# Complex retention: a short GpSimd addition between each two of a group's eight indirect gathers

## The chip, the cores and the metric

The program runs on one core of a Trainium2 chip. The metric is the device time of one execution in microseconds (us). The kernel before took 2213.47 us, the median of three runs that went from 2210.53 to 2215.66 us.

## The reference

The reference is a small language-model tower of depth two over 128 sequences of 128 tokens with 128 features. Cut to what matters here:

```python
h = tok_embedding(x)                              # three gathered rows a token, summed
h = h + retention(layernorm(h))                   # layer 0
h = h + top2_of_8_experts(layernorm(h))           # layer 0: each token goes to two experts
h = h + complex_retention(layernorm(h))           # layer 1: the stage that the change touches
h = h + merged_ffn(layernorm(h))                  # layer 1

def complex_retention(x):                         # 8 heads of 16 features
    q, k, v = xh @ wq, xh @ wk, xh @ wv           # complex
    y = ((q @ k.T) * decay_mask) @ v              # real part
    y = group_norm(y) * gn_scale + gn_bias
    g = real(x @ w1)
    return real((g * sigmoid(g) * y) @ w2)
```

The sum of the two experts' results into `h` is done at the head of the complex retention stage: for each token two rows of the experts' output, which lies in device memory by slot, are gathered, weighted and added.

## The kernel before, in words

Four phases follow one another, each a block with one hand-written stream of instructions an engine: retention (`a_` names), experts (`b_`), complex retention (`c_`), merged feed-forward (`d_`). The activations `h_all` stay in SBUF, [128 positions, 128 sequences, 128 features]. In an execution the complex retention phase lies from about 1279 to 1740 us.

That phase works on 32 groups of 4 sequences (`NG` = 32, `GB` = 4) in a software pipeline: `run_steps` (from line 89) issues, on each engine, steps in which several groups are in flight, each at another point. The first steps are written out, then a hardware loop holds 24 groups, two in one turn, then the last are written out. The order of work inside a step is fixed by the `step` function of each engine. The engines are tied by semaphores alone.

GpSimd's step (from line 1501) has three parts:

- `scale_q` (line 1496) writes `c_q_late` of the group that is three behind;
- `gather` (lines 1469 to 1481) waits until its own positions are copied (`pos_ready`) and until VectorE has used up the rows that it is about to overwrite (`h_ready`). Then `take_pos` (line 1467) copies the next group's positions to `c_cur_pos`, once the gathers that read that half have landed. Then eight indirect DMAs (line 1478) follow, one for each of 4 sequences and 2 experts. Each brings 128 rows of 128 floats from `done` to `c_rows`, and the eight increase one semaphore, `gathered`, by 16 each;
- `scale_k` (line 1489) writes `c_k_early` of the group that is one behind. It waits for `xn_ready` from ScalarE.

VectorE waits for all eight gathers of a group (line 1818), then computes `combine`: four operations at line 1821 and four at line 1828, each with two inputs in SBUF. Statistics of the layer norm follow (lines 1835 to 1850), ScalarE normalises (line 1699), and then `scale_k` and TensorE's transposes can go on. TensorE's `make_state` needs `c_k_early`, and its `values` needs `c_q_late`. After the first group's result is in `h_all`, the SP queue loads the next phase's 4736 KB table `tv` (line 1459).

Of the kernel before, what the change touches and what calls it, by code (L numbers as in the profile page):

```python
# [7 lines left out]
ALU = mybir.AluOpType  # L8
# [6 lines left out]
P = 128  # L15
# [3 lines left out]
GB = 4  # L19
GT = GB * T  # L20
NG = NB // GB
# [67 lines left out]
def run_steps(eng, step, stop, first=FIRST, loop=LOOP, last=LAST):  # L89


    for n in range(first, loop):
        step(Step(n, n % 2, n // 2))
    with eng.Fori(0, (stop - loop) // 2) as j:
        step(Step(j * 2 + loop, 0, j + loop // 2))
        step(Step(j * 2 + loop + 1, 1, j + loop // 2))
    for n in range(stop, last):
        step(Step(n, n % 2, n // 2))
# [17 lines left out]
def over(ap, shape):  # L116
    return ap.to_broadcast(shape)
# [1227 lines left out]
def complex_retention_phase(nc, h_all, w_all, pos_all, done_d, wqk_d, wv_d, w1_d, w2_d, gn_d, decay_d, k_decay_d,  # L1345
# [8 lines left out]
    with ExitStack() as ctx:  # L1354
        def sb(name, shape, dt=F32):
            return ctx.enter_context(nc.sbuf_tensor("c_" + name, shape, dt))

        def sem(name):
            return ctx.enter_context(nc.semaphore("c_" + name))
# [17 lines left out]
        eps = sb("eps", [P, 1])  # L1377
        pair_mask, of_head = blocks[:, 0:32], (blocks[:, 32:33], blocks[:, 33:34])
        cur_pos = sb("cur_pos", [P, 2, GB, 2], U32)
        rows = sb("rows", [P, 2, GB, 2, D])  # L1380
        first_in = sb("first_in", [P, GB, D])
        stats = sb("stats", [P, GB, 6])
# [23 lines left out]

        loaded = sem("loaded")
        prepared = sem("prepared")
        pos_ready = sem("pos_ready")
        gathered = [sem("gathered0"), sem("gathered1")]  # L1410
        first_ready = sem("first_ready")
        h_ready = sem("h_ready")
# [39 lines left out]
        @block.sync  # L1452
        def _(sp):
            for dst, src in ((ident, ident_d), (wqk, wqk_d), (wv, wv_d), (w1, w1_d), (w2, w2_d), (gn, gn_d),
                             (decay, decay_d), (k_decay, k_decay_d), (q_decay, q_decay_d), (blocks, blocks_d)):
                sp.dma_start(dst[:], src).then_inc(loaded, 16)

            sp.wait_ge(h_done, 1)
            sp.dma_start(tv[:], tv_d).then_inc(tv_loaded, 16)

        @block.gpsimd
        def _(pool):
            def take_pos(g):

                if g.is_past(2):
                    pool.wait_ge(gathered[g.par], g.turn * (2 * GB * 16))
                pool.tensor_copy(cur_pos[:, g.par, :, :], pos_all[:, bass.ds(g.n * GB, GB), :]).then_inc(pos_ready, 1)

            def gather(g):

                pool.wait_ge(pos_ready, g.n + 1)
                if g.is_past(2):
                    pool.wait_ge(h_ready, g.n - 1)
                if not (isinstance(g.n, int) and g.n == NG - 1):
                    take_pos(g.after())
                for b in range(GB):
                    for k in range(2):
                        pool.indirect_dma_start(  # L1478
                            out=rows[:, g.par, b, k, :], out_offset=None, in_=done_d,
                            in_offset=bass.IndirectOffsetOnAxis(ap=cur_pos[:, g.par, b, k:k + 1], axis=0),  # L1480
                        ).then_inc(gathered[g.par], 16)

            def scale_k(g):
                pool.wait_ge(xn_ready, g.n + 1)
                if g.is_past(1):
                    pool.wait_ge(state_full, g.n)
                else:
                    pool.wait_ge(loaded, 16 * LOADS)
                pool.tensor_tensor(k_early[:], xn[0:L, g.par, :, :], over(k_decay[0:L].unsqueeze(1), [L, GB, D]),
                                ALU.mult).then_inc(k_early_ready, 1)  # L1490

            def scale_q(g):
                pool.wait_ge(q_ready, g.n * 2 + 2)
                if g.is_past(2):
                    pool.wait_ge(z_full, g.n * 2 - 2)
                pool.tensor_tensor(
                    q_late[:, g.par, :, :, :].rearrange("p c b t -> p (c b) t"),
                    q[:, g.par, :, :, L:T].rearrange("p c b t -> p (c b) t"),
                    over(q_decay[:].unsqueeze(1), [P, 2 * GB, L]), ALU.mult).then_inc(q_late_ready, 1)

            def step(s):
                if g := s.at(-3):
                    scale_q(g)
                if g := s.at(0):
                    gather(g)
                if g := s.at(-1):
                    scale_k(g)

            take_pos(Group(0, 0, 0))
            run_steps(pool, step, NG - 2, C_FIRST, C_LOOP, C_LAST)  # L1510

# [1434 lines left out]
def build(nc, a, out):  # L2946

    sent = nc.dram_tensor("sent", (LIST * E + SPARE_ROWS, D), F32, kind="Internal").ap()
    done = nc.dram_tensor("done", (BIG * TILE + SMALLS * SMALL, D), F32, kind="Internal").ap()
    b2_rows = nc.dram_tensor("b2_rows", (2, SEQS, D), F32, kind="Internal").ap()  # L2950
    ident = a["tabs_c"][:, 2 * P:3 * P]
    with ExitStack() as ctx:
        tv_loaded = ctx.enter_context(nc.semaphore("tv_loaded"))

        tv = ctx.enter_context(nc.sbuf_tensor("tv", [P, BLOCKS, P], F32))
        h_all = ctx.enter_context(nc.sbuf_tensor("h_all", [P, NB, D], F32))
        with ExitStack() as routed:
            w_all = routed.enter_context(nc.sbuf_tensor("w_all", [P, NB, 2], F32))
            pos_all = routed.enter_context(nc.sbuf_tensor("pos_all", [P, NB, 2], U32))
            routing = (routed.enter_context(nc.sbuf_tensor("slots", [P, 2, P], I32)),  # L2960
                       routed.enter_context(nc.sbuf_tensor("list_end", [P, E], I32)),
                       routed.enter_context(nc.sbuf_tensor("moves", [P, 2, 2, E], F32)),
                       routed.enter_context(nc.sbuf_tensor("ident_b", [P, P], F32)))
            retention_phase(nc, h_all, w_all, pos_all, routing, sent, a["ids"].bitcast(U32), a["table"], a["wq"],
                            a["wqs"], a["wkkv"], a["gn_w"], a["gn_b"], a["tabs"], a["tabs_c"], a["gate_w"],
                            a["gate_c"], a["slot_c"])
            experts_phase(nc, pos_all, routing, sent, done, a["pack"])
            complex_retention_phase(nc, h_all, w_all, pos_all, done, a["c_qk"], a["c_v"], a["c_w1"], a["c_w2"],
                                    a["c_gn"], a["c_decay"], a["c_k_decay"], a["c_q_decay"], a["c_blocks"], ident, tv, a["tv"],
                                    tv_loaded)  # L2970
        merged_phase(nc, h_all, out, tv, tv_loaded, a["rows9"], a["coef"], a["gfc1"], a["gfc1_b"], a["gfc2"], a["gfc2_b"],
                     a["diag"], ident, b2_rows)
# [48 lines left out]
```

## Time and profile before

| | us |
|---|---|
| median of three runs | 2213.47 |
| the profiled execution's own time | 2211.51 |
| its span | 2209.8 |
| TensorE busy, whole span | 1972.0 (89%) |
| VectorE busy | 1469.3 (66%) |
| ScalarE busy | 1340.2 (61%) |
| GpSimd busy | 1067.4 (48%) |
| the 256 gathers of line 1478, busy | 244.3, mean 954 ns |
| idle time just before those gathers | 77.1 |

Busy shares over the whole span mix four phases. What one phase is limited by has to be read from stretches inside it. Idle time that stands as "issue" is time in which the engine waited for nothing that the profile shows.

### The profile page before, as it was taken

To read this page: it belongs to the slowest core of one execution; us is meant where nothing else is said; L and a number is where in the kernel's file an instruction comes from. 1 tells how busy PE (TensorE), PEld (TensorE's weight loads), DVE (VectorE), ACT (ScalarE), POOL (GpSimd) and SP (SyncE) were. 2 spreads that over 40 slices of the span, in tenths; PEclk is the share of its full clock that TensorE was granted. 3 is DMA by queue.
4 is the path that set the end of the run, shared out by engine and by line. 5 is a ranking of instruction groups with operands and counts; after the bars stand their busy time and mean duration, and the time that the engine had idled before them with its cause. 6 is when DMAs were issued, how large, how long until landed. Compare 5 with 4: busy or idle time off the path is not lost. (4 is left out here: it accounts for less than half of the span.)

```text
span 2209.8 us, 56983 instructions
## 1 busy us (share of the span) xinstructions
PE 1972.0 (89%) x19420; PEld 1467.4 (66%) x19420; DVE 1469.3 (66%) x4270; ACT 1340.2 (61%) x2844; POOL 1067.4 (48%) x1133
## 2 busy tenths in 40 slices
PE   5988888878788599999999958999999799999997
PEld 2554454545455377777777736777777499999997
DVE  3877787878778422222322247999999578888877
ACT  3766565655656222222222237998999588998885
POOL 3577676666666670000000067777776023333334
PEclk8999999999999699999999969999999799999999
DMA  2122122121211255555555523111111011111111
GB/s 74 54 63 65 52 59 59 53 64 55 63 52 40 86 165 165 161 158 160 157 163 162 159 69 127 42 39 39 42 40 31 6 30 40 40 40 47 42 45 35
DMA packets 101867, 168.12 MB, mean 76 GB/s; under 512 B 19714, under 2 KB 50699, under 8 KB 101620
## 3 DMA queue, kind: packets, MB, share of 16 engines
q1 hardware_dynamic: 70900, 87.99, 14.5%
q0 software_dynamic: 30848, 78.56, 11.9%
q8 instruction: 73, 1.20, 0.2%
q14 instruction: 46, 0.38, 0.1%
HBM read 121.45 MB, written 45.02 MB: 75 GB/s over the span
## 5 line engine op out<-in xcount | busy, mean ns | idle before, releaser
L1304 DVE TENSOR_SCALAR b_hT<-b_hbank,b_w 128x512 f32<-128x512 f32 (+1 forms) x156 | 105.8, 678 | 367.7 <-PE b_hbank L1248 367.6
L348 POOL DMA_INDIRECT sent<-a_xn_mid,a_pos_cur x256 | 250.0, 977 | 173.2 <-ACT a_z L629 70.9
L1278 ACT ACTIVATE b_hT<-b_hbank,b_w 128x512 f32<-128x512 f32 (+1 forms) x156 | 98.2, 630 | 322.8 <-PE b_hbank L1248 322.8
L1478 POOL DMA_INDIRECT c_rows<-done,c_cur_pos x256 | 244.3, 954 | 77.1 <-issue 77.1
L1258 PE MATMUL b_bank<-b_w,b_hT 128*128 128x128 f32 x2160 | 254.2, 275 | 2.0 <-DVE b_hT L1304 2.0
L1258 PEld LDWEIGHTS b_bank<-b_w,b_hT 128*128 128x128 f32 x2160 | 247.5, 192 | 2.3 <-DVE b_hT L1304 2.2
L1248 PE MATMUL b_hbank<-b_xT,b_w 128*128 128x512 f32 (+1 forms) x624 | 247.2, 539 | 0.8 <-DMA b_w<-pack_dram 0.8
L1224 POOL DMA_DIRECT2D done<-b_y x78 | 42.3, 542 | 424.0 <-DVE b_y L1312 405.9
L1248 PEld LDWEIGHTS b_hbank<-b_xT,b_w 128*128 128x128 f32 x624 | 113.4, 192 | 87.8 <-issue 83.2
L333 POOL DMA_INDIRECT a_rows<-table_dram,a_cur_ids x128 | 149.4, 1167 | 34.8 <-issue 34.8
L1857 DVE TENSOR_TENSOR c_masked<-c_bank,c_decay 128x512 f32<-128x512 f32 x256 | 162.6, 678 | 5.3 <-PE c_bank L1586 5.1
L2552 ACT ACTIVATE d_wm<-d_bank 128x448 f32<-128x448 f32 (+1 forms) x160 | 147.0, 1089 | 25.9 <-PE d_bank L2278 25.5
L2731 DVE COPY d_wm<-d_bank 128x448 f32<-128x448 f32 (+1 forms) x160 | 144.0, 1044 | 21.3 <-PE d_bank L2278 21.3
L760 DVE TENSOR_TENSOR a_masked<-a_scores,a_tabs 128x1024 f32<-128x1024 f32 x128 | 153.3, 1219 | 3.9 <-PE a_scores L490 2.5
L2278 PE MATMUL d_bank<-d_g_diag,tv 64*128 64x112 f32 (+1 forms) x2368 | 144.7, 277 | 6.6 <-ACT d_wm L2552 4.8
L2278 PEld LDWEIGHTS d_bank<-d_g_diag,tv 64*128 64x128 f32 x2368 | 137.9, 190 | 12.7 <-ACT d_wm L2552 6.1
L2188 POOL TENSOR_TENSOR d_res<-d_res,d_b_all 128x512 f32<-128x512 f32 x32 | 40.6, 1269 | 207.8 <-ACT d_res L2571 207.8
L2303 PE MATMUL d_bank<-d_wm,d_hT 128*128 128x128 f32 x1024 | 135.3, 277 | 0.3
L2287 PE MATMUL d_bank<-d_xT,d_wm 128*128 128x128 f32 x1024 | 135.4, 277 | 0.0
L2287 PEld LDWEIGHTS d_bank<-d_xT,d_wm 128*128 128x128 f32 x1024 | 124.7, 192 | 8.4 <-issue 6.7
L2303 PEld LDWEIGHTS d_bank<-d_wm,d_hT 128*128 128x128 f32 x1024 | 124.2, 192 | 5.8 <-issue 3.8
L415 PE MATMUL a_bank<-a_rows,a_tabs_c 128*128 128x512 f32 x64 | 45.5, 799 | 91.3 <-DMA a_rows<-table_dram,a_cur_ids 90.5
(256 smaller groups left out, 4521.8 us busy)
## 6 DMA issues: line engine op xcount, KB each, us to landing
b_w<-pack_dram SPq DMA_DIRECT2D x78, 258.0 KB, 2.7
b_w<-pack_dram SPq DMA_DIRECT2D x78, 256.0 KB, 2.8
b_x<-sent SPq DMA_DIRECT2D x57, 256.0 KB, 2.7
done<-b_y POOLq DMA_DIRECT2D x57, 256.0 KB, 2.3
d_b_all<-b_rows SPq DMA_DIRECT2D x32, 256.0 KB, 3.5
out_dram<-h_all SPq DMA_DIRECT2D x32, 256.0 KB, 2.3
b_b<-pack_dram SPq DMA_DIRECT2D x78, 64.0 KB, 1.9
tv<-tv_dram SPq DMA_DIRECT2D x1, 4736.0 KB, 15.6
```

The source lines that it names most:

```text
L333: pool.indirect_dma_start(out=rows[:, p, b, :], out_offset=None, in_=table_d, in_offset=bass.IndirectOffsetOnAxis(ap=cur_ids[:, p * GB + b ...
L348: pool.indirect_dma_start(out=sent_d, out_offset=bass.IndirectOffsetOnAxis(ap=pos_cur[:, g.par, b, k:k + 1], axis=0), in_=xn_mid[:, g.par, ...
L760: v.tensor_tensor(masked[:, p, 2 * i:2 * i + 2, :, :, :].rearrange("p r b a t -> p (r b a) t"), score_banks[i][:].rearrange("p r (x t) -> ...
L1248: nc.tensor.matmul(h_bank[c][:, 0:s.rows], w[:, s.par, c * P:(c + 1) * P], xT[:, 0:s.rows], start=True, stop=True).then_inc(h_full, 1)
L1258: m = nc.tensor.matmul(y_bank[s.par][:, j * D:(j + 1) * D], hT[:, c, j * P:(j + 1) * P], w[:, s.par, W2 + c * D:W2 + (c + 1) * D], start=( ...
L1478: pool.indirect_dma_start(out=rows[:, g.par, b, k, :], out_offset=None, in_=done_d, in_offset=bass.IndirectOffsetOnAxis(ap=cur_pos[:, g.pa ...
L1857: v.tensor_tensor(masked[:, p, r, :, :, :, :].rearrange("p i c k t -> p (i c k) t"), score_bank[r][:].rearrange("p (x t) -> p x t", t=L), ...
L2278: m = nc.tensor.matmul(banks[who][:, at:at + n], tv[half, blocks[j], :], g_diag[half, 0:cols[j], :], start=True, stop=True)
L2287: m = nc.tensor.matmul(banks[who][:, j * T:(j + 1) * T], wm[:, s, 0, c * P:(c + 1) * P], xT[:, q.par, s, :], start=True, stop=True)
L2303: m = nc.tensor.matmul(bank[:, (s % GB) * D:(s % GB + 1) * D], hT[:, s % AHEAD, c, :], wm[:, s, 1, c * D:(c + 1) * D], start=(c == 0), sto ...
L2552: nc.scalar.activation(wm[:, :, half, at:at + n].rearrange("p s f -> p f s"), bank[:, 0:n * SEQS].rearrange("p (f s) -> p f s", s=SEQS), A ...
L2731: v.tensor_copy(wm[:, :, half, at:at + n].rearrange("p s f -> p f s"), bank[:, 0:n * SEQS].rearrange("p (f s) -> p f s", s=SEQS)).then_inc ...
```

## The change

`pos_ready` becomes `gather_step`, which counts eight steps a group: one for the copy of the positions and seven for additions. Ahead of every gather but a group's first, `space_out` waits for the previous count of that semaphore (for the first one this is the copy of the next group's positions, where there is one, for the others the previous addition) and issues one `tensor_tensor` addition on GpSimd of 128 partitions x 192 floats, `w_all` + `w_all`, into a tile `spacer` that nothing reads. So 7 additions a group and 224 in all are new. No gather, and no work of another engine, is changed.

```diff
+        spacer = sb("spacer", [P, 192])
-        pos_ready = sem("pos_ready")
+        gather_step = sem("gather_step")
...
+            w_part = w_all[:].rearrange("p b k -> p (b k)")[:, 0:192]
...
-                pool.tensor_copy(cur_pos[:, g.par, :, :], pos_all[:, bass.ds(g.n * GB, GB), :]).then_inc(pos_ready, 1)
+                pool.tensor_copy(cur_pos[:, g.par, :, :], pos_all[:, bass.ds(g.n * GB, GB), :]).then_inc(gather_step, 1)
...
-                pool.wait_ge(pos_ready, g.n + 1)
+                pool.wait_ge(gather_step, g.n * (2 * GB) + 1)
...
                 for b in range(GB):
                     for k in range(2):
+                        if b or k:
+                            space_out(g, b * 2 + k)
                         pool.indirect_dma_start(
...
+            def space_out(g, i):
+
+                taken = 1 if isinstance(g.n, int) and g.n == NG - 1 else 2
+                pool.wait_ge(gather_step, g.n * (2 * GB) + (taken + i - 1))
+                pool.tensor_tensor(spacer[:], w_part, w_part, ALU.add).then_inc(gather_step, 1)
```

On GpSimd, in the hardware loop, one group stands like this before (from the scaling of `c_q_late` to that of `c_k_early`):

```order
L1496 TENSOR_TENSOR c_q_late<-c_q,c_q_decay 128x512
L1471 REGISTER_ALU
L1466 ISA
L1467 ISA
L1467 COPY c_cur_pos<-pos_all 128x8
L1478 DMA c_rows<-done,c_cur_pos 128x128 x8
L1489 TENSOR_TENSOR c_k_early<-c_xn,c_k_decay 64x512
```

The eight gathers stand in a row, with nothing between them.

The same place on GpSimd now, down to the third gather:

```order
L1507 TENSOR_TENSOR c_q_late<-c_q,c_q_decay 128x512
L1474 ISA
L1469 ISA
L1470 ISA
L1470 COPY c_cur_pos<-pos_all 128x8
L1483 DMA c_rows<-done,c_cur_pos 128x128
L1491 REGISTER_ALU
L1492 TENSOR_TENSOR c_spacer<-w_all 128x192
L1483 DMA c_rows<-done,c_cur_pos 128x128
L1491 REGISTER_ALU
L1492 TENSOR_TENSOR c_spacer<-w_all 128x192
L1483 DMA c_rows<-done,c_cur_pos 128x128
```

The last three rows come five times more before `c_k_early`. The register operation computes the count that the addition waits for; it is there in the loop alone.

On GpSimd at the head of the phase, groups 0 and 1, before:

```order
L1461 UNCONDITIONAL_BRANCH
L1467 COPY c_cur_pos<-pos_all 128x8 x2
L1478 DMA c_rows<-done,c_cur_pos 128x128 x8
L1467 COPY c_cur_pos<-pos_all 128x8
L1478 DMA c_rows<-done,c_cur_pos 128x128 x8
L1489 TENSOR_TENSOR c_k_early<-c_xn,c_k_decay 64x512
```

Here sixteen gathers stand behind one another with only a copy of positions between the eighth and the ninth.

The same place on GpSimd now, down to the third gather of group 0:

```order
L1462 UNCONDITIONAL_BRANCH
L1470 COPY c_cur_pos<-pos_all 128x8 x2
L1483 DMA c_rows<-done,c_cur_pos 128x128
L1492 TENSOR_TENSOR c_spacer<-w_all 128x192
L1483 DMA c_rows<-done,c_cur_pos 128x128
L1492 TENSOR_TENSOR c_spacer<-w_all 128x192
L1483 DMA c_rows<-done,c_cur_pos 128x128
```

The additions stand in these groups as in all others, without the register operations.

## Rows read from the trace of the kernel before

**Rows 1.** Page, part 1: busy us, share, instructions of each engine, whole span.
```profile
PE 1972.0 (89%) x19420; PEld 1467.4 (66%) x19420; DVE 1469.3 (66%) x4270; ACT 1340.2 (61%) x2844; POOL 1067.4 (48%) x1133
```

**Rows 2.** Busy time by stretch, two of them inside the complex retention phase.
```profile
core 0: us, PE busy (x) PEld busy (x) DVE busy (x) ACT busy (x) POOL busy (x), PEclk, DMA share, GB/s
1400.00:1500.00 100.00, 98.12 (x1779) 70.64 (x1781) 92.59 (x250) 89.97 (x167) 78.88 (x86) 1.00 0.16 40
1500.00:1600.00 100.00, 98.64 (x1786) 71.44 (x1783) 93.57 (x247) 91.01 (x172) 79.81 (x86) 1.00 0.15 40
```

**Rows 3.** Timeline, one GpSimd step: start, duration, what [idle before <- releaser].
```profile
1502.24 1.26 POOL L1489 TENSOR_TENSOR c_k_early<-c_xn,c_k_decay 64x512 f32<-64x512 f32 x1 [0.40 <-ACT c_xn L1699]
1503.47 1.27 POOL L1496 TENSOR_TENSOR c_q_late<-c_q,c_q_decay 128x512 f32<-128x512 f32 x1
1504.69 0.25 POOL L1467 COPY c_cur_pos<-pos_all 128x8 uint32 x1
1505.10 1.01 POOL L1478 DMA_INDIRECT c_rows<-done,c_cur_pos  x1 [0.16 <-issue]
1506.42 0.94 POOL L1478 DMA_INDIRECT c_rows<-done,c_cur_pos  x1 [0.30 <-issue]
...
1513.91 0.94 POOL L1478 DMA_INDIRECT c_rows<-done,c_cur_pos  x1 [0.30 <-issue]
1515.14 1.27 POOL L1489 TENSOR_TENSOR c_k_early<-c_xn,c_k_decay 64x512 f32<-64x512 f32 x1 [0.29 <-ACT c_xn L1699]
```

**Rows 4.** Waits of GpSimd, 1280 to 1700 us: total us, times, longest.
```profile
POOL c_rows L1478 <- issue: 77.1, 256, 1.6
POOL c_k_early L1489 <- ACT c_xn L1699: 8.0, 21, 1.0
POOL c_cur_pos L1467 <- DMA c_rows<-done,c_cur_pos: 7.5, 3, 5.3
```

**Rows 5.** Single GpSimd operations by tile: ns min/median/max, first and last start.
```profile
L2179 POOL TENSOR_TENSOR d_g_diag<-d_g,d_diag x8: 373/374/376, 1767.0 to 2144.9; 128x112 f32<-128x112 f32 x8
...
L1218 POOL TENSOR_TENSOR b_pos_f<-b_pos_f,b_moved x16: 721/724/729, 783.8 to 818.3; 128x256 f32<-128x256 f32 x16
...
L1478 POOL DMA_INDIRECT c_rows<-done,c_cur_pos x256: 940/944/1077, 1280.1 to 1695.6; - x128
```

**Rows 6.** Timeline, GpSimd in the first phase: indirect, compute, copy, indirect.
```profile
414.72 0.97 POOL L348 DMA_INDIRECT sent<-a_xn_mid,a_pos_cur  x1 [0.30 <-issue]
415.71 1.28 POOL L374 TENSOR_TENSOR a_qx<-a_qa,a_qb 128x512 f32<-128x512 f32 x1
416.91 0.20 POOL L319 COPY a_cur_ids<-a_ids 128x4 uint32 x1
417.27 1.01 POOL L333 DMA_INDIRECT a_rows<-table_dram,a_cur_ids  x1 [0.16 <-issue]
```

**Rows 7.** Timeline, VectorE and ScalarE beside the step of rows 3.
```profile
1504.01 1.68 DVE L1821 SCALAR_TENSOR_TENSOR c_first_in<-c_rows,w_all,h_all 128x128 f32<-128x128 f32 x4
1505.84 1.17 DVE L1828 SCALAR_TENSOR_TENSOR h_all<-c_rows,w_all,c_first_in 128x128 f32 x4 [0.15 <-DVE c_first_in L1821]
...
1513.43 1.64 ACT L1699 ACTIVATE c_xn<-h_all,c_shift,c_rstd 128x128 f32 x4
```

**Rows 8.** Timeline around the load of the next phase's table.
```profile
1351.48 0.33 SPq L1459 DMA_DIRECT2D tv<-tv_dram  x1
...
1360.38 0.24 POOL L1467 COPY c_cur_pos<-pos_all 128x8 uint32 x1 [5.30 <-DMA c_rows<-done,c_cur_pos]
```

**Rows 9.** Timeline, the last gather and the last combine.
```profile
1695.64 0.94 POOL L1478 DMA_INDIRECT c_rows<-done,c_cur_pos  x1 [0.30 <-issue]
...
1698.78 1.76 DVE L1821 SCALAR_TENSOR_TENSOR c_first_in<-c_rows,w_all,h_all 128x128 f32<-128x128 f32 x4
```

**Rows 10.** Busy time by stretch in the first phase, columns as in rows 2.
```profile
444.00:448.00 4.00, 0.00 (x0) 0.00 (x0) 0.74 (x2) 1.88 (x4) 3.52 (x5) 0.96 0.53 148
448.00:452.00 4.00, 3.96 (x6) 1.70 (x6) 1.98 (x3) 0.63 (x1) 2.37 (x3) 0.61 0.10 33
```

## The prediction

> **What bounds the kernel now.** I read the page first: over the whole span GpSimd is busy 48% and TensorE 89% [rows 1]. That average says nothing of the phase that is changed, so I went on to busy time by stretch inside it. From 1400 to 1600 us TensorE shows 98%, VectorE 93%, ScalarE 90% and GpSimd 79 to 80%, at the full granted clock of 1.00, the 2.4 GHz level [rows 2]. The reader is to see two things. Four engines are close to their limits at once. And GpSimd's 79% is too low a reading: the timeline of one step shows its gathers 1.25 us apart, 0.94 of it busy and 0.30 "issue" [rows 3]. In such a gap GpSimd waits for no one, and before all 256 gathers it comes to 77.1 us [rows 4]. So the gap belongs to the cost of a gather.
>
> With it the step adds up so. From the start of `c_k_early` to `c_q_late` 1.23, from there to the copy 1.22, from the copy to the first gather 0.41, from the first gather to the second 1.32, from the second to the eighth 7.49 (six times 1.25), and from the eighth to the next `c_k_early` 1.23: 12.90 us in all [rows 3]. Only the last 0.29 of it, before `c_k_early`, is a wait for ScalarE's `c_xn`. GpSimd is thus free for 0.3 of 12.9 us, 2%. Over the whole stretch of gathers its waits for others sum to 8.0 us before `c_k_early` in 21 steps and 7.5 us before the copy of positions in 3 steps [rows 4]. What is added to GpSimd's step beyond that lengthens the step.
>
> **The change part by part.** It removes nothing. It adds 7 additions in each of 32 groups, 224 in all, each with a wait, and a semaphore under another name.
>
> *The length of one addition.* No GpSimd addition of 192 columns stands in the trace. The nearest rows are 128x112 at 374 ns and 128x256 at 724 ns [rows 5]. On the line between them, 2.43 ns a column, 192 columns take 374 + 80 x 2.43 = 568 ns. I take 0.57 us; the two rows are the bounds.
>
> *What it costs between two gathers.* The first phase shows the sequence indirect DMA, computation, copy, indirect DMA: the computation starts 0.02 us after the DMA's end (414.72 + 0.97 = 415.69, then 415.71), and the DMA behind the copy starts 0.16 us after it [rows 6]. The same 0.16 stands behind the copy in rows 3, where the following gather takes 1.01 us and not 0.94. So from gather to gather there will be 1.01 + 0.02 + 0.57 + 0.16 = 1.76 us instead of 1.25. The gap of 0.30 goes, one of 0.18 comes, the gather grows by 0.07. The first interval already has the 1.01 (1.32 us), which would make the mean rise over a group slightly smaller, so I take 0.50 us an addition: 224 x 0.50 = 112 us. The bounds: with the short row and a gather that stays at 0.94, 0.37 + 0.18 - 0.30 = 0.25 us, or 56 us; with the long row and 1.01, 0.72 + 0.18 - 0.30 + 0.07 = 0.67 us, or 150 us. A gain by the gathers' getting shorter is a rival below; nothing in the 256 durations, 940 ns at least and 944 at the median [rows 5], supports it.
>
> *The waits and the register operations.* The additions wait for a count that GpSimd itself gave, one gather (about 1 us) earlier, or for the copy, also a gather earlier. I cost these at nothing, since the gather ahead covers them; without that cover a semaphore's way would come on top of each. A computation behind an indirect DMA starts 0.02 us after it [rows 6], so nothing else is charged.
>
> *What hides the added time.* The waits of GpSimd for `c_xn`, 8.0 us, are used up first. Before `c_k_early` the rest of the pipeline has 11.1 us from the combine's start to the end of `c_xn` (1504.01 to 1515.07) [rows 7], and the rows of the last group were used 2.2 us after their last gather's end (1696.58 to 1698.78) [rows 9]. That is 13.3 us from a group's last gather to its `c_xn`, and GpSimd will take 12.6 + 7 x 0.50 = 16.1 us for the same way round. So the wait goes and GpSimd alone sets the step, with 2.8 us to spare for the others.
>
> *The load of `tv`.* The copy of positions waited 5.3 us behind it [rows 8]. It is triggered by VectorE about 10 us after a combine, so it will meet GpSimd at another gather of the group. It may cost nothing (a gain of 5.3) or some 3 us more. I leave it as it is.
>
> *The read ports.* When the combine began at 1504.01, while `c_q_late` ran until 1504.74, its four operations took 1.68 us; the next four, beside a gather, took 1.17 [rows 7]. The first four waited, about 0.5 us, for GpSimd's computation. The additions also read SBUF and follow in just that stretch: the second four of the combine will meet the first addition. I take one addition a group held back by half of one combine operation (1.17 / 4 / 2 = 0.15 us): 32 x 0.15 = 5 us; nothing at the one end, two additions held by a whole operation, 0.29 x 2 x 32 = 19 us, at the other. The Trainium skill, "SBUF — State Buffer", section "Who interferes with whom", says that a VectorE operation with two SBUF inputs contends with a GpSimd operation that reads SBUF, and that the one that issues second is blocked until the first ends. The 1.68 us row agrees. By that rule VectorE's loss would be hidden in its free 3 us, and only GpSimd's own blocked additions count.
>
> *The tail.* Behind the last gather nothing is added. The rest of the pipeline has no backlog there any more, so I take off 1 us.
>
> The sum: 112 - 8 + 5 - 1 = 108 us. The profiled execution took 2211.5 us, 2 us below the median of the runs shown, which is inside their spread. 2211.5 + 108 = 2319.5; for the tv load's likelier side I take 1.5 off and say 2318 us.
>
> **The rivals.**
>
> *The additions vanish in the shadow of the gathers.* The Trainium skill, "Perfetto Trace Analysis", section "DMA Instruction — SWDGE (GPSIMD)", says that two of GpSimd's eight processors write an indirect DMA's descriptors, and each processor has its own queue; six would be free for the addition. As a mechanism of this kernel, the step would stay at 12.9 us and the time at 2212. Against it: in rows 6 the two indirect DMAs lie 2.55 us apart instead of 1.27 (0.97 + 0.30) with 1.48 us of computation and copy between them. Only 0.2 us was hidden. A partial cover is a case of its own: with 0.25 us an addition, 56 - 8 = 48 us and 2260.
>
> *Spaced gathers get cheaper, and the kernel faster.* The 0.94 us could hold a wait for the descriptors of the gather before. From the point at which a gather falls under 1.25 - 0.75 = 0.50 us, GpSimd's step would shrink. The place where it could be gained is small, since TensorE is at 98% and VectorE at 93% there: only the first two groups, where GpSimd runs alone, at some 2 us each, so 2207 us. Against it: the gather behind a copy, the spaced one of today, takes 1.01 us [rows 3].
>
> *TensorE's clock falls and the chain grows.* TensorE will have about 3 us without work in each step. In the first phase 4 us without any (444 to 448) were followed by 4 us at a granted clock of 0.61, between the levels of 1.2 and 2.4 GHz [rows 10]. Some 3 us at the low level add 1.5 us to a step's matmuls; that is within the 2.8 us to spare. If the whole chain grows by 1 us more than is free, some 30 steps cost 30 us more: 2348 us.
>
> **How the numbers follow.** My forecast (GpSimd sets the step, 0.40 to 0.60 us an addition, 2295 to 2340) has 0.78; the partial cover 0.07; the full cover 0.04; faster 0.03; the clock and the chain 0.08. The range: with 0.41 us an addition, 92 - 8 = 84 us and 2295; with 0.57 us, 128 - 8 + 5 = 125 us and 2336. It is 2293 to 2338, which leaves about 2 in 10 outside. A change below 0.2% (4.4 us) can't be told from none here. Faster has 0.03, the same 0.05 (the full cover, and a little for effects that cancel), slower 0.92.
>
> **What would show it.** In the profile of the changed kernel: 224 additions of about 0.57 us; gathers about 1.75 us apart, and their "issue" gap 0.16; GpSimd's step at 16.1 us instead of 12.9, without waits for `c_xn`; GpSimd busy about 90% in a stretch inside the phase, TensorE, VectorE and ScalarE down to about 80, 75 and 73%; VectorE waiting for `c_rows` in nearly every step. The other phases keep their lengths. I would be wrong if the gathers stay 1.25 us apart with the additions between them, if `c_k_early` still waits for `c_xn`, or if the gathers' own durations change.

## The result and the profile after

The changed kernel takes 2299.47 us (median of 8 runs, 2296.85 to 2307.66), the kernel before 2213.2 us beside it (median of 8 runs, 2210.53 to 2215.66). The ratio is 1.0395, with a 95% interval of 1.038 to 1.041: 86 us slower. The forecast was 2318 us in a range of 2293 to 2338. The profiled execution took 2297.32 us, 85.8 us more than the profiled one before.

The first row is the page of the changed kernel, part 1; the other two are the additions and gathers of the phase as groups of instructions (line, what, count | busy us, mean ns | idle before and its releaser):

```profile
PE 1986.2 (87%) x19420; PEld 1479.6 (64%) x19420; DVE 1490.2 (65%) x4270; ACT 1340.6 (58%) x2844; POOL 1190.1 (52%) x1357
...
L1483 POOL DMA_INDIRECT c_rows<-done,c_cur_pos x256 | 249.1, 973 | 44.0 <-issue 40.2 <-POOL c_spacer L1492 3.8
L1492 POOL TENSOR_TENSOR c_spacer<-w_all 128x192 f32<-128x192 f32 x224 | 116.1, 518 | 4.3
```

GpSimd's busy time rises by 122.7 us, and 224 additions of 518 ns are 116.1 of it. Its idle time before the gathers falls from 77.1 to 44.0 us. The gathers themselves take 973 ns on average instead of 954.

Busy time by stretch of the changed kernel, to be held against [rows 2]:

```profile
1400.00:1500.00 100.00, 85.91 (x1474) 62.65 (x1475) 82.83 (x212) 76.31 (x144) 90.77 (x117) 0.95 0.14 36
1500.00:1600.00 100.00, 85.25 (x1451) 61.76 (x1455) 79.65 (x200) 75.16 (x141) 89.91 (x115) 0.97 0.13 33
```

GpSimd has gone from 79 to 90%, TensorE from 98 to 85, VectorE from 93 to about 81, ScalarE from 90 to about 76. One engine leads now; before, TensorE, VectorE and ScalarE stood at 90% or more and GpSimd at 79.

The timeline of one GpSimd step of the changed kernel, the counterpart of [rows 3]:

```profile
1534.66 1.28 POOL L1500 TENSOR_TENSOR c_k_early<-c_xn,c_k_decay 64x512 f32<-64x512 f32 x1
1535.89 1.28 POOL L1507 TENSOR_TENSOR c_q_late<-c_q,c_q_decay 128x512 f32<-128x512 f32 x1
1537.11 0.27 POOL L1470 COPY c_cur_pos<-pos_all 128x8 uint32 x1
1537.54 1.02 POOL L1483 DMA_INDIRECT c_rows<-done,c_cur_pos  x1 [0.16 <-issue]
1538.57 0.51 POOL L1492 TENSOR_TENSOR c_spacer<-w_all 128x192 f32<-128x192 f32 x1
1539.25 0.97 POOL L1483 DMA_INDIRECT c_rows<-done,c_cur_pos  x1 [0.16 <-issue]
1540.24 0.51 POOL L1492 TENSOR_TENSOR c_spacer<-w_all 128x192 f32<-128x192 f32 x1
1540.91 0.97 POOL L1483 DMA_INDIRECT c_rows<-done,c_cur_pos  x1 [0.16 <-issue]
...
1550.20 1.28 POOL L1500 TENSOR_TENSOR c_k_early<-c_xn,c_k_decay 64x512 f32<-64x512 f32 x1
```

The step is 15.54 us (1534.66 to 1550.20), against 12.90. From one gather to the next it is 1.66 us (1539.25 to 1540.91), against 1.25: 0.97 + 0.02 + 0.51 + 0.16. No wait stands before `c_k_early` any more. And in GpSimd's and VectorE's waits over the whole phase:

```profile
DVE c_first_in L1832 <- DMA c_rows<-done,c_cur_pos: 93.1, 32, 10.4
...
POOL c_cur_pos L1470 <- DMA c_rows<-done,c_cur_pos: 9.3, 3, 7.1
```

VectorE now waits for gathered rows in all 32 groups; in the kernel before it did so in 8, for 27.4 us in all. This is what it looks like when the engine that gathers sets the step.

### The profile page after: what moved, and what is told of

Same layout as the page of the kernel before. It is cut to its first block and busy times, and to the rows that moved or that the text cites. A ratio compares the mean times of both kernels' runs of the same rounds, so it can differ in the third digit from the quotient of the medians.

```text
span 2295.3 us, 57363 instructions
## 1 busy us (share of the span) xinstructions
PE 1986.2 (87%) x19420; PEld 1479.6 (64%) x19420; DVE 1490.2 (65%) x4270; ACT 1340.6 (58%) x2844; POOL 1190.1 (52%) x1357
## 5 line engine op out<-in xcount | busy, mean ns | idle before, releaser
L1483 POOL DMA_INDIRECT c_rows<-done,c_cur_pos x256 | 249.1, 973 | 44.0 <-issue 40.2
L2742 DVE COPY d_wm<-d_bank 128x448 f32<-128x448 f32 (+1 forms) x160 | 145.4, 1060 | 20.8 <-PE d_bank L2289 20.8
```

What stands on the lines that cost most here:

```text
L1483: pool.indirect_dma_start(out=rows[:, g.par, b, k, :], out_offset=None, in_=done_d, in_offset=bass.IndirectOffsetOnAxis(ap=cur_pos[:, g.pa ...
L2742: v.tensor_copy(wm[:, :, half, at:at + n].rearrange("p s f -> p f s"), bank[:, 0:n * SEQS].rearrange("p (f s) -> p f s", s=SEQS)).then_inc ...
```

## The experiments

Twelve kernels were run. The first five change the additions, the sixth asks what held the kernel before, and the last six take up what the traces showed beside that: the load of the next phase's table, and the place of `c_q_late`.

### Additions of 8 columns

```diff
-                pool.tensor_tensor(spacer[:], w_part, w_part, ALU.add)
+                pool.tensor_tensor(spacer[:, 0:8], w_part[:, 0:8], w_part[:, 0:8], ALU.add)
```

> The kernel after with each of the 224 additions cut from 192 to 8 columns, waits and places kept. Theory (GpSimd sets the step, and an addition costs its own length less the 0.12 us by which the gap between gathers shrinks): an addition of some 0.10 us, gathers 0.97 + 0.02 + 0.10 + 0.16 = 1.25 us apart as before, GpSimd's step back near 12.9 us, 2210 to 2222 us. Rival (the break costs by itself, through the wait and the gather's new start, whatever the addition's length): at least 0.2 us each stays, 2255 us or more.

Measured: 2231.08 us, ratio 1.0087 (1.0070 to 1.0104), 18.8 us above the kernel before. It lies between the two expectations. The timeline shows why:

```profile
1528.52 0.21 POOL L1492 TENSOR_TENSOR c_spacer<-w_all 128x8 f32<-128x8 f32 x1
1528.89 0.97 POOL L1483 DMA_INDIRECT c_rows<-done,c_cur_pos  x1 [0.16 <-issue]
1529.88 0.20 POOL L1492 TENSOR_TENSOR c_spacer<-w_all 128x8 f32<-128x8 f32 x1
1530.24 0.96 POOL L1483 DMA_INDIRECT c_rows<-done,c_cur_pos  x1 [0.16 <-issue]
```

An addition of 8 columns takes 0.21 us, not 0.10: about 0.2 us of an addition do not depend on its columns. Gathers are 1.35 us apart, 0.10 more than before, and 224 x 0.10 = 22 us. The 8 us of waits for `c_xn` are used up first (no such wait is left while gathers are issued), which leaves 14. The two profiled executions differ by 16 us (2227.45 against 2211.51), the medians by 19; the few us between I did not follow. So the break itself costs about what the addition's own length and the gaps add up to, far from the rival's 0.2 us each, but the shortest addition is long enough to cost.

### Additions of 256 columns

```diff
-            w_part = w_all[:].rearrange("p b k -> p (b k)")[:, 0:192]
+            w_part = w_all[:].rearrange("p b k -> p (b k)")[:, 0:256]
```

> The kernel after with additions of 256 columns and not 192. Theory: an addition takes between 0.66 us (192 columns took 0.515, 512 take 1.27, on the line between) and 0.72 us (the in-place row of 256 before), so 0.15 to 0.21 us more each, 224 of them, all on the path: 34 to 46 us on top of 2299, so 2333 to 2346. Rival (part of an addition is hidden): less than 25 us more.

Measured: 2323.19 us, ratio 1.0502 (1.0482 to 1.0522), 23.7 us above the changed kernel. By the total alone the rival would have won. The lengths say otherwise:

```profile
L1492 POOL TENSOR_TENSOR c_spacer<-w_all x224: 618/622/739, 1286.0 to 1808.5; 128x256 f32<-128x256 f32 x112
```

An addition grew from 0.515 to 0.622 us only, and 224 x 0.107 = 24.0 us. All of the growth is in the time, nothing is hidden. My price for the longer addition was wrong, not the step's bound, and the rival's mark, less than 25 us, could not tell the two apart.

### The same additions behind the eighth gather

```diff
-                        if b or k:
-                            space_out(g, b * 2 + k)
                         pool.indirect_dma_start(
...
                         ).then_inc(gathered[g.par], 16)
+                for i in range(1, 2 * GB):
+                    space_out(g, i)
```

> The kernel after with the same seven additions all behind the group's eighth gather and not between the gathers. Theory (amount counts, not place): gathers 1.25 us apart again; seven additions add 7 x 0.48 = 3.3 us if each starts as the one before ends, which makes a step of 15.9 us and 2311; but each now waits for the one just before it with nothing to cover the semaphore's way, for which I expect another 0.1 to 0.2 us each, so 2325 to 2355. Rival (the additions between gathers disturb the gathers, and the amount of work is not what costs): 2290 or less.

Measured: 2326.7 us, ratio 1.051 (1.0492 to 1.0527), 27 us above the changed kernel and 114 us above the one before. So the rival, that the place between the gathers is what costs, is out: between the gathers the additions are cheaper than behind them.

```profile
1526.86 4.03 POOL L1492 TENSOR_TENSOR c_spacer<-w_all 128x192 f32<-128x192 f32 x7
1530.85 1.31 POOL L1500 TENSOR_TENSOR c_k_early<-c_xn,c_k_decay 64x512 f32<-64x512 f32 x1
...
1547.55 1.31 POOL L1500 TENSOR_TENSOR c_k_early<-c_xn,c_k_decay 64x512 f32<-64x512 f32 x1
```

Seven additions take 4.03 us, from start to start 0.59 ((4.03 - 0.51) / 6) though one is 0.51 long: about 0.08 us lie between the end of one and the start of the next, which waits for it. I had expected 0.1 to 0.2. Between gathers the same wait was covered. The gathers' gaps of 0.30 stay as well. The step is 16.7 us. That would be 37 us over 32 groups more than the changed kernel; the copies' waits for gathers are 6.7 us shorter in this run (2.6 against 9.3 us), which leaves 30. The two profiled executions differ by 30.4 us (2327.68 against 2297.32).

### Seven different additions

```diff
-                pool.tensor_tensor(spacer[:], w_part, w_part, ALU.add)
+                n, x, y = {1: (8, 0, 0), 2: (64, 0, 0), 3: (112, 0, 0), 4: (192, 0, 0),
+                           5: (192, 0, 64), 6: (256, 0, 0), 7: (128, 0, 128)}[i]
+                pool.tensor_tensor(spacer[:, 0:n], w_part[:, x:x + n], w_part[:, y:y + n], ALU.add)
```

> The kernel after with a different addition in each of a group's seven gaps: 8, 64, 112 and 192 columns with the same operand twice, 192 columns with two operands that are 64 columns apart, 256 columns with the same operand twice, 128 columns with two operands that are 128 columns apart. It asks why 192 columns took 0.515 us and not the 0.568 us interpolated from rows of 112 and 256 columns. Theory (those two rows have another form, one broadcast and one in place, and a plain addition is a line of 2.36 ns a column and 0.06 us through 192 and 512 columns): 0.08, 0.21, 0.33, 0.515, 0.515, 0.67 and 0.36 us. Rival (the same operand twice is read once and is cheaper): 192 columns with two operands take 0.57 us or more, against 0.515 with one. The gathers behind all of them take 0.97 us and start 0.16 us after the addition. Time by the sum of the lengths, 2.67 us against 3.6 in the kernel after: some 28 us below it, 2271.

Measured: 2280.05 us in one run, against 2271 expected. The first six additions of one group, in the order of the table:

```profile
1530.18 0.21 POOL L1493 TENSOR_TENSOR c_spacer<-w_all 128x8 f32<-128x8 f32 x1
...
1531.53 0.31 POOL L1493 TENSOR_TENSOR c_spacer<-w_all 128x64 f32<-128x64 f32 x1
...
1532.99 0.38 POOL L1493 TENSOR_TENSOR c_spacer<-w_all 128x112 f32<-128x112 f32 x1
...
1534.51 0.51 POOL L1493 TENSOR_TENSOR c_spacer<-w_all 128x192 f32<-128x192 f32 x1
...
1536.16 0.60 POOL L1493 TENSOR_TENSOR c_spacer<-w_all 128x192 f32<-128x192 f32 x1
...
1537.90 0.62 POOL L1493 TENSOR_TENSOR c_spacer<-w_all 128x256 f32<-128x256 f32 x1
```

With the same operand twice the lengths lie on 0.20 us plus 1.65 ns a column. So the theory's line, which gave 8 columns 0.08 us, is out. The rival holds: 192 columns take 0.60 us when the second operand lies elsewhere, 0.51 when it is the first one again.

### Which two operands are dear

```diff
+                x, y = {1: (w_part[:, 0:192], w_part[:, 0:192]), 2: (w_part[:, 0:192], w_part[:, 0:192]),
+                        3: (w_part[:, 0:192], w_part[:, 1:193]), 4: (w_part[:, 0:192], w_part[:, 32:224]),
+                        5: (w_part[:, 0:192], w_part[:, 64:256]), 6: (w_part[:, 0:192], d[:, 0:192]),
+                        7: (d[:, 0:192], d[:, 0:192])}[i]
```

> The kernel after with 192 columns in each of the seven gaps and other operands: gaps 1 and 2 the same operand twice, 3 two operands one column apart, 4 32 apart, 5 64 apart, 6 two tiles (from the fifth group on), 7 one tile other than w_all twice (from the fifth group on). It asks why two operands 64 columns apart took 0.61 us and the same twice 0.515. Theory (the same operand twice is cheaper than two of any kind): 0.51, 0.51, 0.60, 0.60, 0.60, 0.60, 0.51 us, so about 0.35 us more a group and some 11 us over the kernel after, 2310 us. Rival (only some distances are dear, as with memory banks): the gaps 3, 4 and 6 differ among themselves.

Measured: 2308.84 us in one run.

```profile
1523.93 0.51 POOL L1498 TENSOR_TENSOR c_spacer<-c_decay 128x192 f32<-128x192 f32 x1
...
1532.81 0.51 POOL L1498 TENSOR_TENSOR c_spacer<-w_all 128x192 f32<-128x192 f32 x1
...
1534.47 0.60 POOL L1498 TENSOR_TENSOR c_spacer<-w_all 128x192 f32<-128x192 f32 x1
1536.21 0.61 POOL L1498 TENSOR_TENSOR c_spacer<-w_all 128x192 f32<-128x192 f32 x1
...
1537.96 0.61 POOL L1498 TENSOR_TENSOR c_spacer<-w_all,c_decay 128x192 f32<-128x192 f32 x1
```

The first row is gap 7 of the group before, another tile read twice: 0.51. The second row is gap 3, two operands one column apart: 0.51 us, as cheap as the same operand. The third and fourth are 32 and 64 columns apart, the fifth is two tiles: 0.60, 0.61 and 0.61. So neither expectation holds fully: gap 3 is not dear, as the theory had it, and among the dear ones the distance makes no difference. What is dear is a second operand that is not the same or the neighbouring data; where between 1 and 32 columns the price comes in was not tried.

### Half the gathers

```diff
-                    for k in range(2):
+                    for k in range(1):
                         pool.indirect_dma_start(
```

> The kernel before with four gathers a group and not eight: the second expert's rows are not gathered (the first's are used in their place), all else is kept. GpSimd's step shrinks by 5 us of its 12.6. Theory (in the kernel before GpSimd and the other engines were at their limits together, 12.6 and 12.9 us): the step stays between 12.3 and 12.9 us, and the time falls by the two first groups (10 us) and part of the wait at the table load, to 2185 to 2203 us. Rival (GpSimd alone held the step in the kernel before, and the others would go faster): a step under 12 us and less than 2180 us.

This kernel also makes the waits for gathered rows count four gathers, and `combine` uses the first expert's rows twice. It leaves out the second expert's rows, so it computes another sum.

Measured: 2194.1 us, ratio 0.992 (0.9896 to 0.9944), 17 us below the kernel before.

```profile
1511.26 1.27 POOL L1489 TENSOR_TENSOR c_k_early<-c_xn,c_k_decay 64x512 f32<-64x512 f32 x1 [5.39 <-ACT c_xn L1699]
...
1524.15 1.27 POOL L1489 TENSOR_TENSOR c_k_early<-c_xn,c_k_decay 64x512 f32<-64x512 f32 x1 [5.26 <-ACT c_xn L1699]
```

The step is 12.89 us, as before (12.90), though GpSimd now waits 5.3 us in each. (In both kernels the loop's steps alternate between 12.9 and 13.0 us.) So in the kernel before the other engines held the step at 12.9 us, and GpSimd, at 12.6, was only just under them. So cheaper gathers could not have shortened the step, and of what is added to GpSimd only the first 0.3 us a step is free. The gain comes from outside the steady steps. The two profiled spans differ by 18.9 us: 8.3 from the first copy of positions to the first `c_k_early` (22.9 us before, 14.6 now), where I had put 10; 7.1 in the steps, nearly all of it in the two behind the table's load (18.3 and 14.0 us before, 12.9 and 12.9 now); 2.1 already ahead of the phase and 1.4 behind its last `c_k_early`.

### The table loaded late

```diff
-            sp.wait_ge(h_done, 1)
+            sp.wait_ge(h_done, NG - 2)
```

> The kernel before with one edit: the 4736 KB table of the next phase is loaded after the 30th group's result and not after the first's, when no gather is left. Theory (the load held up gathers, so that GpSimd stood 5.3 us and TensorE's clock fell behind it): 4 to 9 us faster than the kernel before, 2204 to 2209 us. Rival (the pipeline catches the stall up, or the late load holds up the next phase's small loads near 1742 us): within 2 us of the kernel before, or slower.

Measured: 2204.31 us, ratio 0.9966 (0.9954 to 0.9978), 7 us faster than the kernel before, as the theory had it. GpSimd's copies wait 2.0 us for gathers and not 7.5. The same stretch in the kernel before (first row) and with the late load (second):

```profile
1340.00:1370.00 30.00, 24.66 (x405) 17.70 (x403) 20.83 (x59) 22.81 (x43) 19.81 (x22) 0.89 0.53 196
```

```profile
1340.00:1370.00 30.00, 29.82 (x510) 21.34 (x508) 28.97 (x74) 27.66 (x53) 24.90 (x27) 1.00 0.15 42
```

With the load, VectorE is busy for 20.8 of 30 us and the granted clock is 0.89; without, 29.0 us and 1.00, the 2.4 GHz level.

### `c_q_late` behind the first gather

```diff
             def gather(g, late):
...
                         if late and b * 2 + k == 1:
                             scale_q(late)
                         pool.indirect_dma_start(
```

> The kernel before with the scaling of c_q_late moved from ahead of the copy of positions to between a group's first and second gather, nothing added. Theory (a computation between two gathers trades the 0.30 us gap for 0.02 + 0.16 us, but other engines hold the step too): GpSimd's step is about 0.1 us shorter, its wait for c_xn longer by as much, and the time within 3 us of the kernel before. Rival (place itself matters, the gather behind a computation is dearer, or c_q_late comes too late for TensorE): 10 us slower or more.

Measured: 2233.81 us, ratio 1.0105 (1.0083 to 1.0126), 22 us slower with nothing added. GpSimd's step shows 0.16 us behind the moved operation, as behind an addition. VectorE shows the cost:

```profile
1512.00 2.85 DVE L1823 SCALAR_TENSOR_TENSOR c_first_in<-c_rows,w_all,h_all 128x128 f32<-128x128 f32 x4
...
1512.83 1.28 POOL L1498 TENSOR_TENSOR c_q_late<-c_q,c_q_decay 128x512 f32<-128x512 f32 x1
1514.27 0.99 POOL L1480 DMA_INDIRECT c_rows<-done,c_cur_pos  x1 [0.16 <-issue]
```

The combine's first four operations take 2.85 us against 1.68 in [rows 7]. The second of the four, taken alone, runs from 1512.26 for 2.01 us instead of 0.34 and ends 0.16 us after `c_q_late` does (1514.11). The step is 13.91 us (`c_k_early` from 1510.23 to 1524.14), VectorE 95% busy. So neither expectation named the mechanism; the rival's size is right, its causes are not.

### `c_q_late` behind the fourth gather, alone and with the late table

```diff
-                        if late and b * 2 + k == 1:
+                        if late and b * 2 + k == 4:
```

> The kernel before with the scaling of c_q_late moved to between a group's fourth and fifth gather (in the run that put it behind the first, the first four operations of the combine took 2.9 us and not 1.7, and the step 13.9 us and not 12.9). Theory (GpSimd's computations cost VectorE when they overlap the combine, whose operations have two SBUF inputs, and nothing elsewhere): the combine's first four take 1.15 us, VectorE gains 0.5 us a step, the step is 12.5 to 12.9 us, 2200 to 2212 us. Rival (any computation between gathers costs the step, by the gathers or by a late c_q_late): 2225 us or more, as behind the first gather.

> The edits of the last one and the late load of the next phase's table together. Theory: the load's 7 us and what the moved scaling gives add up, 2193 to 2205 us, the fastest kernel here. Rival (both use up the same slack, so that only the load counts): 2204 us, as with the late load alone.

Measured: 2281.52 us, ratio 1.0314 (1.0298 to 1.0331), and with the late table 2280.66 us, ratio 1.0314 (1.0299 to 1.0329). The first of them (one combine, then waits from 1400 to 1690 us):

```profile
1508.94 1.13 DVE L1823 SCALAR_TENSOR_TENSOR c_first_in<-c_rows,w_all,h_all 128x128 f32<-128x128 f32 x4
```

```profile
ACT c_z L1754 <- PE c_bank L1615: 55.8, 26, 5.7
DVE c_rstd L1850 <- ACT c_std L1694: 55.8, 19, 5.7
POOL c_k_early L1491 <- ACT c_xn L1701: 49.7, 18, 3.7
...
PE c_bank L1609 <- POOL c_q_late L1498: 34.1, 18, 3.6
```

Half of the theory holds: off the combine, the four operations take 1.13 us. But the kernel is 70 us slower, as the rival had it with a late `c_q_late`, and the waits name the ring: TensorE waits for `c_q_late`, ScalarE's `c_z` for TensorE, the layer norm behind it in ScalarE's order, then `c_xn` and GpSimd again. The shortest steps are 14.9 us, the mean of those in the loop is 15.4. The late load's 7 us vanish here.

### `c_q_late` ahead of `c_k_early`, alone and with the late table

```diff
-                if g := s.at(-3):
-                    scale_q(g)
                 if g := s.at(0):
                     gather(g)
+                if g := s.at(-2):
+                    scale_q(g)
                 if g := s.at(-1):
                     scale_k(g)
```

> The kernel before with the scaling of c_q_late ahead of that of c_k_early in GpSimd's step (straight behind the eighth gather) and not behind it. Moved behind the first gather it overlapped the combine, moved behind the fourth it came too late for TensorE, so this is the one way left to get it off the combine. Theory (in the kernel before, the combine's 0.5 us of waiting for GpSimd's read of SBUF is part of what holds VectorE's step at 12.9 us): c_q_late fills GpSimd's 0.3 us of waiting for c_xn, the combine overlaps less with GpSimd's computations, the step is 12.5 to 12.8 us, 2199 to 2208 us. Rival (something else holds the step, TensorE's order above all, or c_k_early, now up to 0.9 us later, is waited for): within 2 us of the kernel before, or slower.

> The last kernel with the late load of the next phase's table. Theory: the two add up, 2192 to 2202 us. Rival: only the load counts, 2204 us.

Measured: 2209.13 us, ratio 0.9979 (0.9966 to 0.9993), and with the late table 2206.93 us, ratio 0.9968 (0.9958 to 0.9979). The first of them:

```profile
1505.98 1.27 POOL L1489 TENSOR_TENSOR c_k_early<-c_xn,c_k_decay 64x512 f32<-64x512 f32 x1
1507.09 1.13 DVE L1821 SCALAR_TENSOR_TENSOR c_first_in<-c_rows,w_all,h_all 128x128 f32<-128x128 f32 x4
1507.20 0.28 POOL L1467 COPY c_cur_pos<-pos_all 128x8 uint32 x1
...
1518.64 1.29 POOL L1489 TENSOR_TENSOR c_k_early<-c_xn,c_k_decay 64x512 f32<-64x512 f32 x1
```

```profile
1500.00:1600.00 100.00, 98.75 (x1750) 71.95 (x1754) 88.84 (x245) 91.65 (x172) 80.56 (x86) 1.00 0.14 41
```

The combine is no longer held (1.13 us) and VectorE falls from 93 to 89% busy, but TensorE stays at 98.8%. Steps of about 12.66 us as above, in which GpSimd waits for no `c_xn`, come in short runs behind a longer step (four behind one of 14.26). Then 12.9 and 13.0 us alternate as before, with waits of 0.29 and 0.40 us for `c_xn` (before `c_k_early` at 1570.07 and 1583.07) and the combine still at 1.13. So VectorE's waiting was not what held the steady steps. What does hold them is not shown; TensorE is the busiest engine there. The gain is about 4 us. Together with the late load it is 0.9968, no better than the late load alone (0.9966): the two do not add up. Of the kernels that compute the whole, these two, the late load alone and this order with it, are the fastest: 0.3% below the kernel before.

## Why the prediction was right

**The bound.** Right. GpSimd had 0.3 us free in a step of 12.9, and all beyond it was paid. Half the gathers changed the step by nothing, so the others did hold it before. The waits for `c_xn`, 8.0 us in [rows 4], are gone. The forecast gave the others 13.3 us from a group's last gather to its `c_xn` and had them ready 2.8 us early; in the changed kernel it is 13.1 us (from the gather's end at 1534.64 to 1547.75), and GpSimd takes `c_xn` up 2.4 us later, at 1550.20:

```profile
1533.67 0.97 POOL L1483 DMA_INDIRECT c_rows<-done,c_cur_pos  x1 [0.16 <-POOL c_spacer L1492]
...
1546.11 1.64 ACT L1710 ACTIVATE c_xn<-h_all,c_shift,c_rstd 128x128 f32 x4
```

**The gaps between gathers.** Right to the hundredth: the gap of 0.30 in [rows 3] has become 0.02 and 0.16, as read from [rows 6].

**The gather behind an addition.** Its 1.01 us was read from the gather behind a copy; that one still takes 1.02, but those behind an addition take 0.97. This term was 0.04 x 224 = 9 us too large. The forecast had named a change of the gathers' own durations as a sign of being wrong, though its sum already had them at 1.01: the median went from 944 to 967 ns, a third of what the sum assumed.

**The length of an addition.** 0.57 us was interpolated from rows whose two operands are different data. The addition reads one operand twice and takes 0.515: 0.055 x 224 = 12 us too large. With different operands 192 columns took 0.60, so for these the same line would have been too low: that 0.57 came out too large rather than too small was not foreseen. Together these two put the cost of an addition at 0.50 us where 1.66 - 1.25 = 0.41 was measured, 112 us where 224 x 0.41 = 92 stood. All of the 18.5 us between forecast and result is here. The range held because its lower end was built on just this 0.41 us, which the forecast took as a lower value and gave no row for.

**The waits of the additions.** Right that they cost nothing where a gather covers them, and the kernel with the additions in a row gave the price without cover, 0.08 us each.

**The read ports.** I took 5 us for additions that are held up. The mean length is 518 ns against a median of 515, under 1 us in all. It is VectorE that was held, in time that it had free: the combine's second four, which meet the first addition (1538.57 to 1539.08), took 1.56 us against 1.17 in [rows 7]. The small operation at line 1861 took 0.57 us instead of 0.16, and over all 32 groups 0.56 at the median, though by the records a gather and no addition runs beside the one shown; what held it is not shown:

```profile
1538.27 1.56 DVE L1839 SCALAR_TENSOR_TENSOR h_all<-c_rows,w_all,c_first_in 128x128 f32 x4 [0.15 <-DVE c_first_in L1832]
...
1544.55 0.57 DVE L1861 SCALAR_TENSOR_TENSOR c_shift<-c_mv,c_rstd 128x4 f32<-128x4 f32 x1
```

**The load of `tv`.** I took 1.5 us off; the copies' waits for gathers came to 9.3 us against 7.5, so it cost 1.8. The sign was wrong, within the bounds given.

**The sum**, read from the two traces: 91.7 us more from first to last gather of the 32 groups; 5.0 less between the groups, where nearly all of the 8.0 us of waits for `c_xn` are gone, 1.8 more are waits for landed rows and about 1 came in small pieces; 2.0 less behind the last gather (1696.58 to the end 513.2 us, now from 1784.05 511.3), where I had taken off 1; and 0.8 more ahead of the phase. That is 85.5 us, the difference of the spans (2295.3 and 2209.8).

**The rivals.** No part of the additions is in the gathers' shadow: of the growth from 0.515 to 0.622 us all was paid. Gathers did not get cheaper, and half of them moved no step. The granted clock fell, to 0.77 from 1300 to 1400 us (0.88 before) and to 0.95 to 0.97 behind it, but `c_xn` was in time in every step with gathers: GpSimd's only wait for it, 8.9 us, stands behind the last gather. The busy shares of the others came out somewhat above the forecast (85, 81 and 76% against 80, 75 and 73), which I put down to the lower clock and to operations that are held while they count as busy; no run here takes these apart.

## What to carry to other kernels

A low busy share does not mean a free engine: add up one step from start to start, gaps included, and hold it against the step of the others. Here an engine shown at 79% had 2% to give. An empty computation between gathers is then paid in full, less what the gap between them shrinks by, and a computation that is moved has to miss two things, the operations of another engine that read the same way and the ring in which its result is waited for.

## What the runs showed of the hardware

- A GpSimd addition takes about 0.2 us before any column counts: 8, 64, 112, 192 and 256 columns took 0.21, 0.31, 0.38, 0.51 and 0.62 us with one operand read twice, and 0.60 us at 192 columns with two different operands. One column apart was as cheap as the same operand; 32 apart was not.
- The gap before a gather depends on what stands ahead: 0.30 us behind a gather, 0.16 behind an addition, a moved `c_q_late` or, in the loop's steps, the copy of positions; a computation starts 0.02 us behind a gather.
- A VectorE operation with two SBUF inputs was held by a GpSimd computation that, by the records, started after it. This is the second operation of the combine in the kernel with `c_q_late` behind the first gather (timeline of a stretch in which it stands alone):

```profile
1512.26 2.01 DVE L1823 SCALAR_TENSOR_TENSOR c_first_in<-c_rows,w_all,h_all 128x128 f32<-128x128 f32 x1
```

At its usual 0.34 us it would have ended at 1512.60, 0.23 us before `c_q_late`'s start at 1512.83; it ended at 1514.27. The Trainium skill, "SBUF — State Buffer", section "Who interferes with whom", says that the one that issues first keeps the port pair and the other is blocked. The blocking to the end agrees, the order as recorded does not. Either GpSimd's hold begins before its recorded start or VectorE's operation began to read after its own; the trace can't say which.
